# Linear attention on one core: the order of two low-part subtractions on VectorE in odd slots

## Chip, cores and metric

The kernel runs on one core of one Trainium2 chip. The metric is the device time of one execution in microseconds (us); shown are the median, the lowest and the highest of three runs. The engines are TensorE (PE in the rows; PEld is its load of stationary weights), VectorE (DVE), ScalarE (ACT), GpSimd (POOL) and SyncE (SP, which issues the DMAs).

## What is computed

The reference is a two-layer block over 2 sequences of 512 tokens with 512 features, in float32. The first layer is a linear attention with a feed-forward product and low-rank additions beside it; the second is a softmax attention with a gated feed-forward beside it. Only the linear attention is touched. It has 32 heads of 128 features:

```
qkv = silu(hidden_states @ qkv_w.T)
...
scores = einsum('bhnd,bhmd->bhnm', cq, ck) * diag_decay
intra = einsum('bhnm,bhmd->bhnd', scores, cv)
inter = einsum('bhnd,bhde->bhne', cq * q_decay, kv)
kv_next = kv * block_decay + einsum('bhnd,bhne->bhde', ck * k_decay, cv)
...
xf = xf * rsqrt(mean(xf * xf) + EPS)
gate = sigmoid(hidden_states @ gate_w.T)
return gate * (norm_w * xf) @ out_w.T
```

The recurrence over blocks of 32 tokens equals one causal product over the whole sequence, in which the score of token n against token m is weighted by a decay that depends on the head and on n - m. The kernel computes it in that form.

## The kernel before

**Three products for one.** To keep float32 precision, each operand of a matmul is split into a high part (rounded by ScalarE into the type that TensorE takes) and a low part (what is left, a subtraction on VectorE or GpSimd). The helper `mm3` (lines 45 to 49) then issues three matmuls, high by high (L47), high by low (L48) and low by high (L49). So in the trace every product of the kernel stands at one of these three lines, and is told apart by its tiles. In tensor names `_hi` and `_lo` are the parts.

**Pairs, slots and units.** `linear_attention` (line 388) takes the 32 heads two at a time: 16 pairs, `t` = 0 to 15. A pair has four slots, `u` = 0 to 3. One slot holds one unit `U` = 4t + u, which is one head of one sequence: even slots are the first head of the pair, odd slots the second; `u` = 0 and 1 are the first sequence, 2 and 3 the second. The values of both heads are projected together for half of a sequence in each slot, so a slot projects q and k for its own unit, and values that two units share: an even slot's half is kept in block `u // 2` of `v_hi` and `v_lo`, an odd slot's half in block 2.

**Order on each engine.** Each engine has its program written out by hand, in order, with semaphores between engines. Pair 0 is written out, and the others run in loops.
- TensorE (`slot`, line 744): the projections of q and k into `pQK`; the scores of the unit before (`scores`, line 712) into `pS`; the projection of the values into `pV`; the projection of the gate into `pG`; then `values` (line 724), the product of the decayed scores `pr` of the unit before with the values. From pair 1 on, slots 0 and 1 end with `output` (line 735), the output projection of the pair before.
- ScalarE (`slot`, line 568): Silu of q (L572) and of k (L574) into `qk`, `pr_hi` of the unit before (L558), `qk_hi` (L579), Silu of the values into `v` (L582), `v_hi` (L585), the gate's sigmoid (L588), then of the unit before the squares (L563) and `g_hi` (L566). In slot 2 it goes on with `o_hi` (L598) and the high part of the next weights (`w_hi`, L543), in slot 3 with those of the value weights (`wv_hi`, L550) and again `w_hi`.
- VectorE (`slot`, line 658): `earlier` (line 620) multiplies the scores of the unit before with the decay (`pr`, L627 to L630) and takes their low part in three pieces (`pr_lo`, L636); then `qk_lo` (L665), `v_lo` (L669), the gated value `gt` (L644, which waits for `values` of this slot), `g_lo` (L650), in slots 0 and 1 four additions of the output projection (`acc`, L656), and in odd slots a reduction (`sums`, L678) that belongs to the second layer.
- GpSimd (line 514): the low parts of the weights (`w_lo`, L377, three instructions; `wv_lo`, L385; `o_lo`, L522), sums of squares (L507) and differences (L512) for the second layer.

**What waits for the two subtractions.** `qk_lo` is one VectorE instruction over 128x1024 elements, `v_lo` one over 128x512. `scores` of the next slot waits for `qk_lo` (line 714), and ScalarE's Silu of q in the next slot, which overwrites `qk`, too (line 571). `values` waits for `pr_lo` and for `v_lo`, and here odd slots differ:

```
pe.wait_ge(pr_lo_done, 3 * U)
pe.wait_ge(v_lo_done, U + u % 2)
```

In an odd slot `values` needs the `v_lo` of the same slot; in an even slot that of the slot before is enough. ScalarE's Silu of the values in the next slot, which overwrites `v`, waits for `v_lo` as well (line 581). `v_lo` itself waits for `v_hi` of the slot (line 667), `qk_lo` for `qk_hi` (line 663).

Of the kernel before, what the change touches and what calls it, by code (L numbers as in the profile page):

```python
# [33 lines left out]
f32 = mybir.dt.float32  # L34
f32r = mybir.dt.float32r
ALU = mybir.AluOpType
# [15 lines left out]
def ge(engine, semaphore, value):  # L52

    if isinstance(value, int) and value <= 0:
        return
    engine.wait_ge(semaphore, value)
# [331 lines left out]
def linear_attention(nc, m, sem, w0_in, v0_in, o0_in, norm_w_in, slope_in, ahead_in, sw_in, sm_in):  # L388
# [4 lines left out]
    def sbuf(stack, name, shape, dtype=f32):  # L393
        return stack.enter_context(nc.sbuf_tensor(name, shape, dtype, align_bytes=LINE))
# [4 lines left out]
    with ExitStack() as ph:  # L399
# [8 lines left out]
        qk = sbuf(ph, "qk", [P, 2, SEQ])  # L408
        qk_hi = sbuf(ph, "qk_hi", [P, 2, SEQ], f32r)
        qk_lo = sbuf(ph, "qk_lo", [P, 2, SEQ], f32r)  # L410
        v = sbuf(ph, "v", [P, 2, 2 * HD])
        v_hi = sbuf(ph, "v_hi", [P, 3, 2, 2 * HD], f32r)
        v_lo = sbuf(ph, "v_lo", [P, 3, 2, 2 * HD], f32r)
# [22 lines left out]
        s_done = sem("s_done")  # L436
        v_done = sem("v_done")
        gate_done = sem("gate_done")
        pv_done = sem("pv_done")
        out_done = sem("out_done")  # L440
        qk_silu = sem("qk_silu")
        qk_hi_done = sem("qk_hi_done")
        qk_lo_done = sem("qk_lo_done")
# [6 lines left out]
        v_hi_done = sem("v_hi_done")  # L450
        v_lo_done = sem("v_lo_done")
# [12 lines left out]
        block = ph.enter_context(nc.Block())  # L464

        @block.sync
        def _(sp):
            sp.dma_start(slope[:], slope_in).then_inc(tab_loaded, 16)
            sp.dma_start(ahead[:], ahead_in).then_inc(tab_loaded, 16)
            sp.dma_start(norm_w[:], norm_w_in).then_inc(tab_loaded, 16)  # L470

            def weights(t, p):
                ge(sp, w_lo_done, 2 * t + p - 1)
                sp.dma_start(raw[:, p], w0_in[bass.ds(2 * t + p, 1)].rearrange("o p k n -> (o p) k n")).then_inc(w_loaded[p], 16)

            def chunk(c):
                ge(sp, sum_done, c)
                sp.dma_start(sw[:], sw_in[bass.ds(c, 1)].rearrange("o p k n -> (o p) k n")).then_inc(sums_loaded, 16)
                sp.dma_start(sm[:], sm_in[bass.ds(c, 1)].rearrange("o p k n -> (o p) k n")).then_inc(sums_loaded, 16)

            def pair(t, last=False):

                if not last:
                    weights(t + 1, 0)
                ge(sp, o_lo_done, t)
                sp.dma_start(raw_o[:], o0_in[bass.ds(t, 1)].rearrange("o p k n -> (o p) k n")).then_inc(o_loaded, 16)
                chunk(2 * t)
                if not last:
                    ge(sp, wv_lo_done, t + 1)
                    sp.dma_start(raw_v[:], v0_in[bass.ds(t + 1, 1)].rearrange("o p n -> (o p) n")).then_inc(wv_loaded, 16)  # L490
                    weights(t + 1, 1)
                chunk(2 * t + 1)

            pair(0)
            with sp.Fori(1, PAIRS - 1) as t:
                pair(t)
            pair(PAIRS - 1, last=True)
# [40 lines left out]
        def _(act):  # L538
# [13 lines left out]
            def earlier(U, u):  # L552

                for i, (a, z, _) in enumerate(PIECE):
                    ge(act, pr_done, 3 * (U - 1) + i + 1)
                    if i == 0:
                        ge(act, pv_done, U - 1)
                    nc.scalar.activation(pr_hi[:, a:z], pr[:, a:z], ACT.Copy).then_inc(pr_hi_done, 1)  # L558
# [59 lines left out]
        @block.vector  # L618
        def _(dve):
            def earlier(U, u):  # L620

                pp = (u - 1) % 2
                for i, (a, z, bank) in enumerate(PIECE):
                    dve.wait_ge(s_done, 3 * (U - 1) + i + 1)
                    ge(dve, pr_hi_done, 3 * (U - 2) + i + 1)
                    if i < 2:
                        ins = nc.vector.tensor_tensor(pr[:, a:z], bank, decay[:, pp, 0:z - a], ALU.mult)  # L627
                    else:
                        nc.vector.tensor_tensor(pr[:, a:a + 256], bank[:, 0:256], decay[:, pp, 0:256], ALU.mult)
                        ins = nc.vector.tensor_tensor(pr[:, a + 256:z], bank[:, 256:384], decay[:, pp, 0:128], ALU.mult)  # L630
                    ins.then_inc(pr_done, 1)
                for i, (a, z, bank) in enumerate(PIECE):
                    dve.wait_ge(pr_hi_done, 3 * (U - 1) + i + 1)
                    if i == 0:
                        ge(dve, pv_done, U - 1)
                    nc.vector.tensor_tensor(pr_lo[:, a:z], pr[:, a:z], pr_hi[:, a:z].bitcast(f32), ALU.subtract).then_inc(pr_lo_done, 1)  # L636

            def gated(U, t, u):
                v = (u - 1) % 4
                h = 2 * t + v % 2 if u > 0 else 2 * t - 1  # L640
                dve.wait_ge(pv_done, U)
                dve.wait_ge(sig_done, U)
                ge(dve, g_lo_done, U - 1)
                nc.vector.scalar_tensor_tensor(gt[:], pS[:, 3, :], norm_w[:, bass.ds(h, 1)], sig[:, v % 2, :],  # L644
                                               ALU.mult, ALU.mult).then_inc(gt_done, 1)

            def gated_low(U, u):
                v = (u - 1) % 4
                dve.wait_ge(g_hi_done, U)
                nc.vector.tensor_tensor(g_lo[:, v, :], gt[:], g_hi[:, v, :].bitcast(f32), ALU.subtract).then_inc(g_lo_done, 1)  # L650

            def add_out(t, b):

                for j in range(ST):
                    dve.wait_ge(out_done, 8 * (t - 1) + 4 * b + j + 1)
                    nc.vector.tensor_tensor(acc[:, b * ST + j, :], acc[:, b * ST + j, :], obank[j], ALU.add).then_inc(out_added, 1)  # L656

            def slot(t, u, first=False, outs=True):
                U = 4 * t + u
                if not first:  # L660
                    dve.wait_ge(decay_done, t if u == 0 else t + 1)
                    earlier(U, u)
                dve.wait_ge(qk_hi_done, U + 1)
                ge(dve, s_done, 3 * U)
                nc.vector.tensor_tensor(qk_lo[:], qk[:], qk_hi[:].bitcast(f32), ALU.subtract).then_inc(qk_lo_done, 1)  # L665
                block = u // 2 if u % 2 == 0 else 2
                dve.wait_ge(v_hi_done, U + 1)
                ge(dve, pv_done, U - 1)
                nc.vector.tensor_tensor(v_lo[:, block], v[:], v_hi[:, block].bitcast(f32), ALU.subtract).then_inc(v_lo_done, 1)  # L669
                if not first:  # L670
                    gated(U, t, u)
                    gated_low(U, u)
                if outs and u < 2:
                    add_out(t, u)
                if u % 2 == 1:
                    c = 2 * t + u // 2
                    dve.wait_ge(diff_done, c + 1)
                    nc.vector.tensor_reduce(sums[:, bass.ds(c, 1), :].rearrange("p o k -> p (o k)"), sw[:], AX.X, ALU.add,  # L678
                                            apply_absolute_value=True).then_inc(sum_done, 1)

            dve.wait_ge(tab_loaded, 48)
            dve.wait_ge(acc_zero, 2)
            for u in range(4):
                slot(0, u, first=(u == 0), outs=False)
            with dve.Fori(1, PAIRS) as t:
                for u in range(4):
                    slot(t, u)
            dve.wait_ge(decay_done, PAIRS)
            add_out(PAIRS, 0)
            earlier(UNITS, 0)  # L690
            gated(UNITS, PAIRS, 0)
            gated_low(UNITS, 0)
            add_out(PAIRS, 1)
# [956 lines left out]
```

## Time and profile before

| | |
|---|---|
| median of 3 runs | 2770.26 us (2768.62 to 2774.09) |
| the profiled execution | 2771.05 us, span 2769.2 us |
| mean granted TensorE clock | 0.991 |
| TensorE matmul busy | 2686.1 us (97% of the span) |
| VectorE busy | 1763.4 us (64%) |
| ScalarE busy | 1748.2 us (63%) |
| GpSimd busy | 649.4 us (23%) |

The span is the time from the first to the last instruction of the core, and the execution's own time is 1.85 us longer. Busy time is that in which an engine ran instructions; waits, branches and the issue of DMAs don't count. Matmuls overlap, so their start-to-start times are read rather than their durations. In rows of the timeline, a bracket at the end gives the idle time of the engine ahead of the instruction, and which instruction ended it.

### The profile page before, as it was taken

How to read it: one execution, taken by the hardware profiler on the slowest of the kernel's cores; microseconds unless marked ns; L12 is line 12 of the kernel's file. 1: busy time of each engine (PE TensorE's matmuls, PEld its weight loads, DVE VectorE, ACT ScalarE, POOL GpSimd, SP SyncE). 2: the span in 40 equal slices, each digit the busy share in tenths (PEclk: the TensorE clock that was granted, in tenths of full speed). 3: DMA queues.
4: the chain of work that ended last, by engine and by line, in shares of the span. 5: the costliest groups of instructions: out<-in, count | busy, mean ns of one | idle time of the engine just before them, and what ended most of it. 6: DMA issues, size and time to landing. Idle time of an engine off the chain costs nothing. (4 is left out here: it accounts for less than half of the span.)

```text
span 2769.2 us, 41402 instructions
## 1 busy us (share of the span) xinstructions
PE 2686.1 (97%) x14090; PEld 2299.9 (83%) x14090; DVE 1763.4 (64%) x2670; ACT 1748.2 (63%) x2614; POOL 649.4 (23%) x393
## 2 busy tenths in 40 slices
PE   8999999999999999978999999999999999998999
PEld 6888888888888888867888888888888888886777
DVE  4455555555555555556777777777777777775665
ACT  2665566666566666636777877777777877773332
POOL 4422233322233333321111111101111111103331
PEclk9999999999999999988999999999999999999999
DMA  2211111111111111010000000000000000003221
GB/s 114 98 47 53 58 48 48 58 58 58 58 58 58 58 58 58 18 60 8 32 30 30 30 30 29 1 30 30 30 30 30 30 30 30 0 23 107 91 91 45
DMA packets 40065, 128.40 MB, mean 46 GB/s; under 512 B 5281, under 2 KB 5409, under 8 KB 39649
## 3 DMA queue, kind: packets, MB, share of 16 engines
q1 hardware_dynamic: 40032, 128.00, 13.4%
q8 instruction: 17, 0.28, 0.0%
q14 instruction: 16, 0.12, 0.0%
HBM read 125.88 MB, written 2.10 MB: 46 GB/s over the span
## 5 line engine op out<-in xcount | busy, mean ns | idle before, releaser
L47 PE MATMUL pQK<-xT_hi,w_hi 128*128 128x512 f32 x1024 | 409.1, 399 | 4.3 <-DVE xT_lo L117 2.0
L49 PE MATMUL pQK<-xT_hi,w_lo 128*128 128x512 f32 x1024 | 401.6, 392 | 0.0
L48 PE MATMUL pQK<-xT_lo,w_hi 128*128 128x512 f32 x1024 | 400.5, 391 | 0.0
L47 PE MATMUL pV<-wv_hi,xT_hi 128*128 128x256 f32 x1024 | 292.8, 286 | 0.0
L49 PE MATMUL pV<-wv_hi,xT_lo 128*128 128x256 f32 x1024 | 289.6, 283 | 0.0
L48 PE MATMUL pV<-wv_lo,xT_hi 128*128 128x256 f32 x1024 | 289.5, 283 | 0.0
L507 POOL TENSOR_TENSOR sq_acc<-sq_acc,sq 128x512 f32<-128x512 f32 x64 | 82.7, 1292 | 779.7 <-ACT sq L563 779.7
L958 POOL TENSOR_TENSOR w_lo<-raw,w_hi 128x512 fp32r<-128x512 f32 x64 | 82.0, 1302 | 764.2 <-ACT w_hi L990 764.2
L47 PEld LDWEIGHTS pQK<-xT_hi,w_hi 128*128 128x128 f32 x1024 | 193.8, 189 | 42.4 <-issue 3.1
L49 PEld LDWEIGHTS pQK<-xT_hi,w_lo 128*128 128x128 f32 x1024 | 193.4, 189 | 41.6
L627 DVE TENSOR_TENSOR pr<-pS,decay 128x512 f32<-128x512 f32 (+1 forms) x128 | 73.9, 619 | 238.5 <-PE pS L49 236.3
L48 PEld LDWEIGHTS pQK<-xT_lo,w_hi 128*128 128x128 f32 x1024 | 194.1, 190 | 37.5
L48 PEld LDWEIGHTS pV<-wv_lo,xT_hi 128*128 128x128 f32 x1024 | 196.6, 192 | 2.8
L47 PEld LDWEIGHTS pV<-wv_hi,xT_hi 128*128 128x128 f32 x1024 | 196.1, 191 | 2.5
L1135 DVE SCALAR_TENSOR_TENSOR qkn<-qk,gqk,rst 128x512 f32<-128x512 f32 x128 | 90.5, 748 | 168.7 <-ACT rst L1031 168.7
L1020 ACT ACTIVATE sq<-qk 128x512 f32<-128x512 f32 x128 | 81.2, 635 | 182.5 <-DVE qk L1116 182.2
L49 PEld LDWEIGHTS pV<-wv_hi,xT_lo 128*128 128x128 f32 x1024 | 196.1, 191 | 0.0
L1011 ACT ACTIVATE pt_hi<-pS 128x512 fp32r<-128x512 f32 x256 | 131.5, 600 | 90.7 <-PE pS L1198 90.7
L47 PE MATMUL pS<-qk_hi 128*128 128x512 f32 (+3 forms) x512 | 179.1, 350 | 4.3 <-DVE pt_lo L1100 3.3
L49 PE MATMUL pS<-qk_hi,qk_lo 128*128 128x512 f32 (+3 forms) x512 | 182.6, 357 | 0.0
L48 PE MATMUL pS<-qk_lo,qk_hi 128*128 128x512 f32 (+3 forms) x512 | 181.9, 355 | 0.0
L47 PE MATMUL pS<-o_hi,g_hi 128*128 128x512 f32 x448 | 176.9, 395 | 4.9 <-issue 3.4
(220 smaller groups left out, 7228.6 us busy)
## 6 DMA issues: line engine op xcount, KB each, us to landing
raw<-in_w SPq DMA_DIRECT2D x32, 768.0 KB, 4.3
raw_v<-in_v SPq DMA_DIRECT2D x32, 512.0 KB, 5.1
raw_o<-in_o SPq DMA_DIRECT2D x32, 512.0 KB, 4.2
raw<-in_w SPq DMA_DIRECT2D x32, 512.0 KB, 5.8
sw<-in_sum_w SPq DMA_DIRECT2D x32, 336.0 KB, 2.9
sm<-in_sum_m SPq DMA_DIRECT2D x32, 336.0 KB, 3.3
acc<-in_fw SPq DMA_DIRECT2D x14, 512.0 KB, 3.6
acc<-in_fm SPq DMA_DIRECT2D x14, 512.0 KB, 4.4
```

The source lines that it names most:

```text
L47: nc.tensor.matmul(dst, a_hi, b_hi, start=first, stop=False)
L48: nc.tensor.matmul(dst, a_hi, b_lo, start=False, stop=False)
L49: return nc.tensor.matmul(dst, a_lo, b_hi, start=False, stop=last)
L507: nc.gpsimd.tensor_tensor(sq_acc[:, b, :], sq_acc[:, b, :], sq[:], ALU.add).then_inc(sq_added, 1)
L627: ins = nc.vector.tensor_tensor(pr[:, a:z], bank, decay[:, pp, 0:z - a], ALU.mult)
L958: ins = nc.gpsimd.tensor_tensor(w_lo[:, p, k], raw[:, p, k].rearrange("p (c n) -> p c n", c=DC), w_hi[:, p, k].bitcast(f32), ALU.subtract)
L1011: nc.scalar.activation(pt_hi[:, j, :], pS[:, j, :], ACT.Copy).then_inc(pt_hi_done, 1)
L1020: nc.scalar.activation(sq[:, k, :], qk[:, k, :], ACT.Square).then_inc(sq_done, 1)
L1135: nc.vector.scalar_tensor_tensor(qkn[:, k, :], qk[:, k, :], gqk[:, k:k + 1], rst[:, k, :], ALU.mult, ALU.mult).then_inc(qkn_done, 1)
```

## The change

In slots `u` = 1 and 3 VectorE issues `v_lo` ahead of `qk_lo`; in slots 0 and 2 the order stays. The two instructions, their operands and their semaphores are the same. They move into two functions.

```diff
+            def low_qk(U):
+                dve.wait_ge(qk_hi_done, U + 1)
+                ge(dve, s_done, 3 * U)
+                nc.vector.tensor_tensor(qk_lo[:], qk[:], qk_hi[:].bitcast(f32), ALU.subtract).then_inc(qk_lo_done, 1)
+
+            def low_v(U, block):
+                dve.wait_ge(v_hi_done, U + 1)
+                ge(dve, pv_done, U - 1)
+                nc.vector.tensor_tensor(v_lo[:, block], v[:], v_hi[:, block].bitcast(f32), ALU.subtract).then_inc(v_lo_done, 1)
+
             def slot(t, u, first=False, outs=True):
                 U = 4 * t + u
                 if not first:
                     dve.wait_ge(decay_done, t if u == 0 else t + 1)
                     earlier(U, u)
-                dve.wait_ge(qk_hi_done, U + 1)
-                ge(dve, s_done, 3 * U)
-                nc.vector.tensor_tensor(qk_lo[:], qk[:], qk_hi[:].bitcast(f32), ALU.subtract).then_inc(qk_lo_done, 1)
-                block = u // 2 if u % 2 == 0 else 2
-                dve.wait_ge(v_hi_done, U + 1)
-                ge(dve, pv_done, U - 1)
-                nc.vector.tensor_tensor(v_lo[:, block], v[:], v_hi[:, block].bitcast(f32), ALU.subtract).then_inc(v_lo_done, 1)
+                if u % 2 == 0:
+                    low_qk(U)
+                    low_v(U, u // 2)
+                else:
+                    low_v(U, 2)
+                    low_qk(U)
                 if not first:
                     gated(U, t, u)
                     gated_low(U, u)
```

## Rows read from the trace of the kernel before

**Rows 1.** The page: TensorE, VectorE and ScalarE over the whole span.

```profile
PE 2686.1 (97%) x14090; PEld 2299.9 (83%) x14090; DVE 1763.4 (64%) x2670; ACT 1748.2 (63%) x2614; POOL 649.4 (23%) x393
```

**Rows 2.** Windows, the linear attention and one pair: length, then busy by engine, clock, DMA.

```profile
80.00:1215.00 1135.00, 1116.63 (x6069) 975.99 (x6068) 622.02 (x858) 696.23 (x936) 354.27 (x217) 1.00 0.16 53
...
631.80:703.50 71.70, 70.67 (x385) 61.77 (x385) 39.34 (x54) 43.98 (x59) 22.90 (x14) 1.00 0.16 56
```

**Rows 3.** Who waited for whom, 80 to 1215 us: total us, times, longest us.

```profile
DVE v_lo L669 <- ACT v_hi L585: 24.9, 34, 0.8
...
PE pS L47 <- DVE v_lo L669: 14.4, 14, 1.0
```

**Rows 4.** Timeline of TensorE, slot 3 of pairs 0, 7 and 14: start, length, instruction.

```profile
127.50 0.47 PE L47 MATMUL pS<-pr_hi,v_hi 128*128 128x512 f32 x1 [0.96 <-issue]
...
627.98 0.39 PE L48 MATMUL pG<-xT_lo,w_hi 128*128 128x512 f32 x1
628.20 0.39 PE L49 MATMUL pG<-xT_hi,w_lo 128*128 128x512 f32 x1
629.62 0.50 PE L47 MATMUL pS<-pr_hi,v_hi 128*128 128x512 f32 x1 [1.03 <-DVE v_lo L669]
629.95 0.39 PE L48 MATMUL pS<-pr_lo,v_hi 128*128 128x512 f32 x1
...
1131.75 0.50 PE L47 MATMUL pS<-pr_hi,v_hi 128*128 128x512 f32 x1 [1.03 <-DVE v_lo L669]
```

**Rows 5.** Timeline of VectorE, the same slot 3 of pair 7.

```profile
623.50 4.33 DVE L636 TENSOR_TENSOR pr_lo<-pr,pr_hi 128x512 fp32r<-128x512 f32 x3
627.75 1.21 DVE L665 TENSOR_TENSOR qk_lo<-qk,qk_hi 128x1024 fp32r<-128x1024 f32 x1
628.88 0.68 DVE L669 TENSOR_TENSOR v_lo<-v,v_hi 128x512 fp32r<-128x512 f32 x1
631.80 0.75 DVE L644 SCALAR_TENSOR_TENSOR gt<-pS,norm_w,sig 128x512 f32<-128x512 f32 x1 [2.23 <-PE pS L49]
```

**Rows 6.** Timeline of ScalarE and GpSimd, the same slot.

```profile
626.51 0.64 ACT L585 ACTIVATE v_hi<-v 128x512 fp32r<-128x512 f32 x1
...
622.82 4.59 POOL L377 TENSOR_TENSOR w_lo<-raw,w_hi 128x512 fp32r<-128x512 f32 x3
633.26 1.30 POOL L507 TENSOR_TENSOR sq_acc<-sq_acc,sq 128x512 f32<-128x512 f32 x1 [5.85 <-ACT sq L563]
```

**Rows 7.** Timelines of TensorE and VectorE, slot 0 of pair 8, which follows.

```profile
637.10 0.39 PE L47 MATMUL pS<-qk_hi 128*128 128x512 f32 x1
...
639.78 2.72 DVE L636 TENSOR_TENSOR pr_lo<-pr,pr_hi 128x512 fp32r<-128x512 f32 x3
...
644.62 0.39 PE L47 MATMUL pS<-pr_hi,v_hi 128*128 128x512 f32 x1
```

**Rows 8.** Timeline of VectorE, slot 1 of pair 7, from the low parts on.

```profile
588.28 1.62 DVE L636 TENSOR_TENSOR pr_lo<-pr,pr_hi 128x512 fp32r<-128x512 f32 x3
590.00 1.23 DVE L665 TENSOR_TENSOR qk_lo<-qk,qk_hi 128x1024 fp32r<-128x1024 f32 x1
591.97 0.69 DVE L669 TENSOR_TENSOR v_lo<-v,v_hi 128x512 fp32r<-128x512 f32 x1 [0.74 <-ACT v_hi L585]
595.38 0.75 DVE L644 SCALAR_TENSOR_TENSOR gt<-pS,norm_w,sig 128x512 f32<-128x512 f32 x1 [2.72 <-PE pS L49]
```

**Rows 9.** Timelines of TensorE and ScalarE, slot 1 of pair 7 and the next.

```profile
593.22 0.39 PE L47 MATMUL pS<-pr_hi,v_hi 128*128 128x512 f32 x1
...
603.50 0.60 ACT L572 ACTIVATE qk<-pQK 128x512 f32<-128x512 f32 x1 [4.92 <-PE pQK L49]
...
606.02 0.39 PE L47 MATMUL pS<-qk_hi 128*128 128x512 f32 x1
```

**Rows 10.** Timeline of VectorE, slot 3 of the last pair.

```profile
1201.05 0.69 DVE L669 TENSOR_TENSOR v_lo<-v,v_hi 128x512 fp32r<-128x512 f32 x1 [0.74 <-ACT v_hi L585]
1204.35 0.75 DVE L644 SCALAR_TENSOR_TENSOR gt<-pS,norm_w,sig 128x512 f32<-128x512 f32 x1 [2.62 <-PE pS L49]
```

## The prediction

> **What bounds the kernel now.** I read the page first: TensorE is busy 97% of the span, VectorE and ScalarE less than two thirds each [rows 1]. Then the windows, to cut out the linear attention: TensorE is busy 1116.63 of 1135 us at full granted clock, and in one whole pair 70.67 of 71.70 us [rows 2]. So TensorE sets the pace, and a pair holds about 1.03 us in which it stands still. The list of waits says what for: 14 times, about 1 us each, TensorE waited for VectorE's `v_lo` [rows 3], and in the timeline a 15th such wait, at 127.50, has no releaser that the profile could name [rows 4]. No other wait of TensorE stands in the slots. The timeline places them: the 15 waits stand at 127.50, 199.22 and so on to 1131.75, one pair apart, all ahead of the first `values` matmul of slot 3 [rows 4]. These are pairs 0 to 14; the last pair has none. The reader is to see that one instruction in one slot of four is late, and that everything else in the stage is on time.
>
> **Why it is late there.** In slot 3 of pair 7 VectorE's three `pr_lo` pieces take 4.33 us [rows 5]; in slot 1 the same three take 1.62 us [rows 8]. GpSimd's three `w_lo` run from 622.82 to 627.41 beside the slow ones [rows 6], and slot 1 has no `w_lo` beside it. So `pr_lo` ends at 627.83, `qk_lo` follows at 627.75 (starts overlap by 0.08), `v_lo` at 628.88, and it ends at 629.56; TensorE goes on at 629.62 [rows 4, 5], 0.06 us later. ScalarE's `v_hi`, which `v_lo` needs, was done at 627.15 [rows 6]. In that slot VectorE itself is the late engine, and 1.13 us of `qk_lo` (627.75 to 628.88) stand ahead of the instruction that TensorE waits for. No one waits for this `qk_lo` soon: `scores` needs it at 637.10 [rows 7].
>
> **The price of one wait.** Without a wait matmuls of this size start 0.22 to 0.23 us apart (627.98, 628.20), so the first of `values` would start at 628.43 and the second at 628.65. They start at 629.62 and 629.95 [rows 4]: 1.19 and 1.30 us late. The second counts, since the pipeline has to fill again behind a wait. 15 such waits are 19.5 us, the most that this change can give.
>
> **The change part by part.**
>
> *Slot 3 of pairs 0 to 14, `v_lo` first.* `v_hi` (627.15) is there before `pr_lo` ends, so `v_lo` starts where `qk_lo` did, at 627.75, ends at 628.43, and releases TensorE at 628.49. The first matmul is then 0.06 us late, the second (0.33 us behind the first, as now) at 628.82, 0.17 us late instead of 1.30. Gain: 1.13 us a pair, 15 x 1.13 = 16.95 us. Bounds: from above, the residue vanishes and all 19.5 us are saved. From below, `v_lo` doesn't overlap the end of `pr_lo` and costs 0.1 us more: 15 x 0.1 = 1.5 us less, 15.5 us. I take 16.95, since `qk_lo` stands behind the same `pr_lo` in the row and started with the overlap.
>
> *Slot 3, `qk_lo` second.* It runs from about 628.35 to 629.56. VectorE's next instruction, `gt`, waits for `values`, which now ends some 1.13 us earlier than before, so `gt` starts at about 630.67 instead of 631.80 [rows 5]. 1.1 us of idle time remain between them. Cost nothing; were that cover gone, `gt` would be late by what `qk_lo` overhangs.
>
> *Slot 1 of all 16 pairs and slot 3 of the last, 17 slots.* Here `pr_lo` is fast and VectorE waits 0.74 us for `v_hi` [rows 8, 10]. Of the 34 waits on `v_hi` [rows 3] these are 17; the others are in even slots. In these slots the change adds a wait ahead of `qk_lo`: VectorE stands idle from 589.90 until `v_hi` is done, `v_lo` starts at 591.97 as now, and `qk_lo` moves from 590.00 to about 592.60, ending at 593.8. `v_lo` is no earlier, so TensorE gains nothing (`values` starts at 593.22 without a wait [rows 9]). Behind the wait are queued `qk_lo`, then `gt` at 595.38: 1.5 us to spare. Whoever needs `qk_lo` needs it later: ScalarE's Silu of q at 603.50, `scores` at 606.02 [rows 9]. In the last pair `qk_lo` ends at about 1202.9, ahead of `gt` at 1204.35 [rows 10]. Cost nothing.
>
> A rule of the Trainium skill speaks against this step: TensorE: Matmul & The Clock Gate, section "Architectural detail: the array is 16× 32×32, not 1× 128×128", calls VectorE's queue strictly first in, first out, so nothing can slip past an instruction that waits. The trace agrees where it can: VectorE idles 0.74 us ahead of `v_lo` and starts nothing behind it [rows 8]. With 1.5 us of slack behind the delayed `qk_lo` the rule makes no difference to the sum; its other outcome is the third rival.
>
> *What is moved past.* No DMA, no semaphore and no instruction of another engine moves; SP's and GpSimd's queues are as before. The number of VectorE instructions is the same.
>
> *What is late next.* Once TensorE runs on 1.13 us earlier, the next pair's slot 0 must keep up. There `pr_lo` is slow again, 2.72 us, to 642.50; `values` starts at 644.62 without a wait [rows 7]. That is 2.1 us of slack. Both engines' work follows `values` of slot 3 through `gt`, `g_hi` and `w_hi` on ScalarE, so it should move along; even if it stood still, 2.1 us cover 1.13. Slot 0's `v_lo` is not needed until the slot after. Then the whole pattern, 71.73 us long now, repeats with about 70.6 us.
>
> **The sum.** Against the profiled execution: 2771.05 - 16.95 = 2754.1 us. That run is 0.8 us above the median; from 2770.26 the same step gives 2753.3 us, 0.6% less. A measurement of this kernel can tell about 0.2%, or 5.5 us, from no change.
>
> **Rivals.**
>
> *1. The next piece is caught too.* `v_lo` starts earlier, closer to GpSimd's `w_lo`. In slot 3 three `pr_lo` pieces cost 4.33 us beside `w_lo` instead of 1.62 [rows 5, 8], 0.9 us more a piece. If `v_lo` paid that, it would end at about 629.33, and 0.23 us a pair would be left, 3 us in all: 2767 us, the same. For: `pr_lo` in the same slot pays it. Against: `w_lo` is over at 627.41, 0.34 us before `v_lo` starts, and GpSimd then does nothing until 633.26 [rows 6]. Chance 0.03.
>
> SBUF — State Buffer, section "Who interferes with whom", of the Trainium skill says that a VectorE instruction with two SBUF inputs and a GpSimd instruction that reads SBUF exclude each other, and whichever issues first holds the other up until it is done. By that rule `v_lo` is held only if a GpSimd instruction still runs at 627.75. The trace agrees that none does.
>
> *2. Half is given back.* Slot 0 or 1 finds something that doesn't move along with TensorE, and a wait of some 0.55 us appears there: 15 x 0.55 = 8.2 us lost again, 2762 us, still faster. For: only 1.03 us of 71.70 are idle, so all else is close behind. Against: the 2.1 us of slack in slot 0 and no wait of TensorE in any other slot [rows 3, 7]. Chance 0.03.
>
> *3. Slower: `qk_lo` held behind the new wait.* In the 17 slots with a wait for `v_hi` the delay of 2.6 us passes to `gt`, from there to `g_lo`, the additions of the output, and the `scores` of slot 2, which wait for them. Were all of it on the path, 17 x 2.6 = 44 us less the 17 gained: 2797 us. It decides only if `qk_lo` ends after `gt` could start at 595.38, 1.5 us later than I reckon, and each microsecond beyond that must also outlast what idle time the additions have ahead of `scores` at 606.02 [rows 8, 9]. Chance 0.02.
>
> *4. The change isn't what it says*: the order in the built program is as before, or TensorE's wait was for `pr_lo` and not for `v_lo`. Then 2770 us. The rows name `v_lo`, and `pr_lo` is over 1.73 us before it. Chance 0.01.
>
> **How the numbers follow.** The forecast has 0.91. Its range: a gain of 19.5 to 15.5 us from the median gives 2750.8 to 2754.8, and the three runs of before reach 1.6 us below and 3.8 us above their median, so 2749.2 to 2758.5. It holds over 8 in 10 alone, so it isn't widened to the rivals. Faster: forecast and rival 2, 0.94. Same: rivals 1 and 4, 0.04. Slower: 0.02.
>
> **What would show it.** Right: in slot 3 of pairs 0 to 14 `v_lo` stands directly behind `pr_lo`, the wait of `values` for it shrinks from 1.03 us to 0.1 or goes, a pair measures 70.6 us, and the stage is 17 us shorter with the rest unchanged. In slot 1 VectorE idles some 2 us ahead of `v_lo`, and `gt` starts as soon as `values` ends. Wrong: a `v_lo` much longer than 0.69 us (rival 1), new TensorE waits in slots 0 or 1 (rival 2), a `gt` that starts late behind `qk_lo` (rival 3), or a stage shorter by something that no slot 3 shows.

## The result and the profile after

The kernel after takes 2752.85 us (median of 6 runs, 2751.16 to 2757.49), the kernel before beside it 2770.52 us (6 runs). The ratio is 0.9936 with a 95% interval of 0.9925 to 0.9947: 17.7 us less. The forecast was 2753.3 us.

TensorE's waits for `v_lo` [rows 3, 4] are gone: between 80 and 1190 us the list of waits has none of TensorE's matmuls left. What remains is 0.3 us a pair in front of a weight load (columns: total us, times, longest):

```profile
PEld pS L47 <- DVE v_lo L666: 4.3, 14, 0.3
```

The windows of the kernel after, for the stage up to the last slot and for one pair, in the columns of [rows 2]:

```profile
80.00:1187.60 1107.60, 1107.60 (x6033) 969.69 (x6033) 612.65 (x845) 693.19 (x931) 352.72 (x216) 1.00 0.16 54
...
619.32:689.92 70.60, 70.60 (x385) 61.78 (x384) 39.23 (x56) 43.99 (x60) 22.92 (x14) 1.00 0.16 57
```

A pair is 70.60 us long, and TensorE is busy in all of it. Slot 3 of pair 6 on VectorE, GpSimd and TensorE answers to [rows 4 to 6]:

```profile
544.45 4.33 DVE L636 TENSOR_TENSOR pr_lo<-pr,pr_hi 128x512 fp32r<-128x512 f32 x3
548.71 0.68 DVE L666 TENSOR_TENSOR v_lo<-v,v_hi 128x512 fp32r<-128x512 f32 x1
549.31 1.21 DVE L661 TENSOR_TENSOR qk_lo<-qk,qk_hi 128x1024 fp32r<-128x1024 f32 x1
551.62 0.75 DVE L644 SCALAR_TENSOR_TENSOR gt<-pS,norm_w,sig 128x512 f32<-128x512 f32 x1 [1.10 <-PE pS L49]
...
543.78 4.59 POOL L377 TENSOR_TENSOR w_lo<-raw,w_hi 128x512 fp32r<-128x512 f32 x3
...
549.16 0.39 PE L49 MATMUL pG<-xT_hi,w_lo 128*128 128x512 f32 x1
549.44 0.50 PE L47 MATMUL pS<-pr_hi,v_hi 128*128 128x512 f32 x1
549.78 0.40 PE L48 MATMUL pS<-pr_lo,v_hi 128*128 128x512 f32 x1
```

`pr_lo` is as slow as before and `w_lo` as long. Only the order behind them differs: `v_lo` follows at once, ends at 549.39, and TensorE goes on at 549.44. Without any wait the second matmul of `values` would start two spacings behind 549.16, at 549.61; it starts at 549.78, 0.17 us late in place of 1.30. This rest doesn't show as idle time, since the matmul ahead, 0.39 us long from 549.16, covers it. `qk_lo` is done 1.10 us before `gt` can start. Slot 1 of pair 7 answers to [rows 8]:

```profile
579.86 1.62 DVE L636 TENSOR_TENSOR pr_lo<-pr,pr_hi 128x512 fp32r<-128x512 f32 x3
583.54 0.69 DVE L666 TENSOR_TENSOR v_lo<-v,v_hi 128x512 fp32r<-128x512 f32 x1 [2.06 <-ACT v_hi L585]
584.15 1.22 DVE L661 TENSOR_TENSOR qk_lo<-qk,qk_hi 128x1024 fp32r<-128x1024 f32 x1
586.96 0.75 DVE L644 SCALAR_TENSOR_TENSOR gt<-pS,norm_w,sig 128x512 f32<-128x512 f32 x1 [1.58 <-PE pS L49]
```

VectorE now idles 2.06 us ahead of `v_lo` where it idled 0.74, `qk_lo` starts 4.29 us behind the start of `pr_lo` in place of 1.72 [rows 8], and 1.58 us of idle time remain ahead of `gt`.

**Where the span's 19.4 us come from.** The profiled execution of after (2751.62 us, span 2749.8) is 19.4 us shorter than that of before, 2.5 more than the slots explain. Three marks in the timelines tell the parts: the first `gt`, and two waits in the tail, behind the last slot. First those of the kernel before:

```profile
98.67 0.75 DVE L644 SCALAR_TENSOR_TENSOR gt<-pS,norm_w,sig 128x512 f32<-128x512 f32 x1 [2.61 <-PE pS L49]
...
1210.85 0.50 PE L47 MATMUL pS<-qk_hi 128*128 128x512 f32 x1 [1.04 <-DVE acc L656]
...
1222.23 0.67 PE L47 MATMUL pS<-o_hi,g_hi 128*128 128x512 f32 x1 [3.41 <-issue]
```

The same three of the kernel after:

```profile
98.18 0.75 DVE L644 SCALAR_TENSOR_TENSOR gt<-pS,norm_w,sig 128x512 f32<-128x512 f32 x1 [1.48 <-PE pS L49]
...
1193.44 0.50 PE L47 MATMUL pS<-qk_hi 128*128 128x512 f32 x1 [1.04 <-DVE acc L656]
...
1203.39 0.53 PE L47 MATMUL pS<-o_hi,g_hi 128*128 128x512 f32 x1 [3.41 <-issue]
```

The first mark is 0.49 us earlier before any slot 3 has run; 0.44 us of it stand already at GpSimd's `kern_lo`, which starts at 30.18 us in place of 30.62, ahead of the first slot. At the second the lead is 17.41 us, so the pairs gave 16.92. At the third it is 18.84: in the tail before, TensorE's granted clock fell to 0.76 for that stretch, and in the tail after it stood at 1.00 (last section). Another 0.6 us come later. The 0.49, 1.43 and 0.6 us lie where the change touches nothing.

### The profile page after: what moved, and what is told of

The parts are those of the page before. It is cut to its first block and busy times, and to the rows that moved or that the text cites. A ratio compares the mean times of both kernels' runs of the same rounds, so it can differ in the third digit from the quotient of the medians.

```text
span 2749.8 us, 41402 instructions
## 1 busy us (share of the span) xinstructions
PE 2683.6 (98%) x14090; PEld 2299.0 (84%) x14090; DVE 1761.2 (64%) x2670; ACT 1748.2 (64%) x2614; POOL 649.5 (24%) x393
```

## The experiments

Nine kernels, each timed in five rounds beside the kernel before; the kernel after stands in the first row of the table. The pair length is the spacing of ScalarE's `decay` rows (L593 before), which come once a pair. The ratios are to the kernel before, with 95% intervals. In the diffs, lines that don't bear on the argument are left out, among them declarations of semaphores.

| run | median, us | before, us | ratio | pair, us |
|---|---|---|---|---|
| after | 2752.85 | 2770.52 | 0.9936 (0.9925 to 0.9947) | 70.61 |
| `v_lo` first in slot 3 alone | 2752.55 | 2770.53 | 0.9937 (0.9923 to 0.9950) | 70.62 |
| `v_lo` first in slot 1 alone | 2770.84 | 2770.53 | 0.9999 (0.9990 to 1.0008) | 71.73 |
| `v_lo` first in all slots | 2754.01 | 2770.99 | 0.9940 (0.9926 to 0.9953) | 70.62 |
| half of `qk_lo` ahead | 2763.38 | 2770.53 | 0.9969 (0.9957 to 0.9981) | 71.20 |
| one and a half `qk_lo` ahead | 2783.11 | 2769.42 | 1.0048 (1.0034 to 1.0062) | 72.46 |
| two `qk_lo` ahead | 2807.62 | 2770.53 | 1.0130 (1.0114 to 1.0145) | 72.99 or 74.57 |
| short `w_lo`, order of before | 2751.03 | 2770.99 | 0.9933 (0.9919 to 0.9947) | 70.43 |
| early difference, order of before | 2751.26 | 2770.99 | 0.9934 (0.9920 to 0.9947) | 70.43 |
| early difference, order of after | 2751.53 | 2770.99 | 0.9930 (0.9917 to 0.9944) | 70.43 |

**Slot 3 alone.** Against the kernel after:

```diff
-                if u % 2 == 0:
+                block = u // 2 if u % 2 == 0 else 2
+                if u == 3:
+                    low_v(U, block)
                     low_qk(U)
-                    low_v(U, u // 2)
                 else:
-                    low_v(U, 2)
                     low_qk(U)
+                    low_v(U, block)
```

> v_lo goes first in slot 3 alone; slot 1 keeps the order of before. Theory (the gain is VectorE's qk_lo taken out from ahead of v_lo in slot 3 of 15 pairs, and nothing else): the whole gain, some 2753 us, ratio to before 0.9936; in slot 1 v_lo starts where it does now behind an idle time of 0.74 us. Rival (slot 1 has a part in the gain, or loses some by the longer wait ahead of qk_lo): more than 3 us off 2753 on either side.

2752.55 us: the whole gain.

**Slot 1 alone.** The same edit with one line different:

```diff
+                if u == 1:
```

> v_lo goes first in slot 1 alone. Theory: no change, 2770.5 us, with TensorE's 15 waits of about 1.03 us in slot 3 as before, VectorE idle some 2.06 us ahead of v_lo in slot 1 and gt of slot 1 at the same place behind values. Rival (the new wait ahead of qk_lo in slot 1 is passed on): up to 16 x 2.6 = 42 us slower. Rival (slot 1 has a part in the gain): below 2767.

2770.84 us: no change. The waits of TensorE are those of before, and in slot 1 VectorE waits as in the kernel after without handing it on. The list of waits and two rows of VectorE's timeline:

```profile
PE pS L47 <- DVE v_lo L666: 14.4, 14, 1.0
...
591.00 0.69 DVE L666 TENSOR_TENSOR v_lo<-v,v_hi 128x512 fp32r<-128x512 f32 x1 [2.06 <-ACT v_hi L585]
...
594.42 0.75 DVE L644 SCALAR_TENSOR_TENSOR gt<-pS,norm_w,sig 128x512 f32<-128x512 f32 x1 [1.58 <-PE pS L49]
```

So the change in slot 1 is neither of use nor of harm.

**All slots.** Against the kernel after:

```diff
-                if u % 2 == 0:
-                    low_qk(U)
-                    low_v(U, u // 2)
-                else:
-                    low_v(U, 2)
-                    low_qk(U)
+                low_v(U, u // 2 if u % 2 == 0 else 2)
+                low_qk(U)
```

> v_lo goes first in all four slots. Theory: the order doesn't matter in slots 0 to 2, where values either needs the v_lo of the slot before or finds VectorE waiting for v_hi anyway: 2753 us, as the kernel after. In slot 2 qk_lo ends some 1.5 us before gt, in slot 0 it ends some 1.5 us before gt. Rival (qk_lo behind a wait for v_hi is late for gt in slot 2 or 0): slower than the kernel after by over 5 us.

2754.01 us, and pairs of 70.62 us. In slots 0 and 2, too, `gt` still waits 1.6 us for `values`. So the order matters in slot 3 and in no other.

**The dose: how much stands ahead of `v_lo`.** Half of `qk_lo`, against the kernel after; `half_qk(U, 0)` subtracts the q part alone (128x512), `half_qk(U, 1)` the k part:

```diff
-                else:
+                elif u == 1:
                     low_v(U, 2)
                     low_qk(U)
+                else:
+                    half_qk(U, 0)
+                    low_v(U, 2)
+                    half_qk(U, 1)
```

> The kernel after, but in slot 3 half of qk_lo (128x512, the q part) stands ahead of v_lo and the other half behind it. Theory (TensorE's wait grows by what stands ahead of v_lo, microsecond for microsecond): a 128x512 subtraction takes 0.60 us from start to start, so 15 x 0.60 = 9 us above the kernel after: 2762 us, and a wait of about 0.5 us ahead of values. Rival (any delay up to some threshold is hidden, or the loss is a fixed cost of a wait however short): 2753 or 2770.

Twice `qk_lo`, against the kernel before:

```diff
+                if u == 3:
+                    nc.vector.tensor_tensor(qk_lo[:], qk[:], qk_hi[:].bitcast(f32), ALU.subtract).then_inc(again_done, 1)
+                    dve.wait_ge(again_done, t + 1)
                 nc.vector.tensor_tensor(qk_lo[:], qk[:], qk_hi[:].bitcast(f32), ALU.subtract).then_inc(qk_lo_done, 1)
```

> The kernel before, with qk_lo of slot 3 issued twice in a row, the second waiting for the first. Theory: some 1.2 us more ahead of v_lo in slot 3 of 15 pairs, 18 us above before: 2789 us, and TensorE's wait grows from 1.03 to some 2.2 us; the last pair, where v_lo waits for v_hi, hardly changes. Rival (something else sets the start of values in slot 3, or slack elsewhere takes it up): less than 10 us above before.

The run with half came out as expected by the theory (2763.38 us, interval of the ratio 2759 to 2765). The run with two did not: 37 us above before where 18 were expected, although the waits had about the length expected, 2.29 us for 2.2. Two windows of one pair each, and two of the first 6.8 us behind a wait, show what came on top (last columns: granted clock, DMA share, GB/s):

```profile
202.60:277.20 74.60, 72.33 (x384) 63.10 (x384) 39.70 (x55) 44.10 (x59) 22.39 (x14) 0.98 0.16 54
277.20:350.20 73.00, 70.71 (x384) 61.78 (x384) 40.57 (x56) 43.99 (x59) 22.90 (x14) 1.00 0.16 55
...
202.60:209.40 6.80, 6.75 (x26) 5.79 (x27) 2.89 (x3) 3.28 (x4) 2.44 (x2) 0.75 0.22 88
277.20:284.00 6.80, 6.73 (x33) 5.80 (x34) 2.89 (x4) 3.77 (x5) 2.94 (x2) 1.00 0.22 89
```

Both stretches follow a wait of the same length. In one the granted clock is 0.75 and TensorE gets 26 matmuls done, in the other 1.00 and 33. The slow pair is 1.6 us longer. Between the first and the last of the 15 waits 10 of 14 pairs are slow, and the stretch behind the last wait is longer by 1.6 us too: 15 x 1.26 + 11 x 1.6 = 36.5 us, against 37.1 measured. To tell this from a cost of the second `qk_lo` itself, one and a half of it, against the run with two:

```diff
-                    nc.vector.tensor_tensor(qk_lo[:], qk[:], qk_hi[:].bitcast(f32), ALU.subtract).then_inc(again_done, 1)
+                    nc.vector.tensor_tensor(qk_lo[:, 0], qk[:, 0], qk_hi[:, 0].bitcast(f32), ALU.subtract).then_inc(again_done, 1)
```

> The kernel before, with the q part of qk_lo (128x512) of slot 3 issued once more ahead of the whole. Theory (each wait costs what stands ahead of v_lo, and TensorE's clock falls behind some waits once they are as long as the 2.29 us of the run with qk_lo twice, where pairs take 72.99 us or 74.57): a wait of about 1.75 us, 15 x 0.7 = 10.5 us above before, 2781 us, if the granted clock stays at 1.00 in all pairs, and pairs of 72.4 us; some pairs of 74.0 us and up to 17 us more, 2798 us, if it falls already here. Rival (the second qk_lo costs more than its duration by itself, whatever the clock): every pair is longer by the same amount above 0.7 us.

2783.11 us, 13.7 above before (9.4 to 17.2 by the interval), all pairs alike at 72.46 us, granted clock 1.00 in the stage. By the pairs it is 15 x 0.73 = 11 us, as expected without a fall of the clock. The waits of the three runs, half, one and a half, and two:

```profile
PE pS L47 <- DVE v_lo L673: 6.9, 14, 0.5
```

```profile
PE pS L47 <- DVE v_lo L673: 24.5, 14, 1.8
```

```profile
PE pS L47 <- DVE v_lo L673: 32.0, 14, 2.3
```

From the start of what stands ahead to the start of `v_lo` the timelines have 0, 0.61, 1.13, 1.85 and 2.39 us (after, half, before, one and a half, two). Above the pair without any wait, 70.43 us (last three rows of the table), the pairs are longer by 0.18, 0.77, 1.30, 2.03 and 2.56 us (the last in pairs at full clock). The difference is 0.16 to 0.18 us every time: a wait here costs what stands ahead of `v_lo` plus that, and none of the five doses was free.

**Why VectorE is late: GpSimd's `w_lo`, cut short.** In [rows 5, 6] the three pieces of `pr_lo` and of `w_lo` are merged into one row each. Read one by one, the last two of each in the same slot of the kernel before are:

```profile
624.07 1.76 POOL L377 TENSOR_TENSOR w_lo<-raw,w_hi 128x512 fp32r<-128x512 f32 x1
624.60 1.65 DVE L636 TENSOR_TENSOR pr_lo<-pr,pr_hi 128x384 fp32r<-128x384 f32 x1
625.80 1.61 POOL L377 TENSOR_TENSOR w_lo<-raw,w_hi 128x512 fp32r<-128x512 f32 x1
626.18 1.65 DVE L636 TENSOR_TENSOR pr_lo<-pr,pr_hi 128x384 fp32r<-128x384 f32 x1
```

Both `pr_lo` pieces end 0.42 us behind the `w_lo` that was running when they started (626.25 behind 625.83, 627.83 behind 627.41), and the last `w_lo` ends 1.16 us behind the `pr_lo` ahead of it (627.41 behind 626.25), as if the two engines took turns. To test whether `w_lo` is what slows `pr_lo`, this run leaves out all but 32 columns of one of the three weight blocks in `w_lo` of each next pair's first head.

```diff
                 if not last:
-                    split_low0(nc, m, pool, 2 * t + 2, 0)
+                    pool.wait_ge(w_hi_done, 2 * t + 3)
+                    nc.gpsimd.tensor_tensor(w_lo[:, 0, 2, 3, 0:32], raw[:, 0, 2, 384:416], w_hi[:, 0, 2, 3, 0:32].bitcast(f32), ALU.subtract).then_inc(w_lo_done, 1)
```

> The kernel before, with GpSimd's w_lo for the first head of the next pair cut to 32 columns (the rest of that low part stays that of pair 0 and is left out). Theory (slot 3 is late because GpSimd's w_lo slows VectorE's pr_lo there): pr_lo in slot 3 takes some 1.62 us in place of 4.33, VectorE waits for v_hi as in slot 1, the 15 waits of TensorE are gone, 19.5 us less: 2751 us with the order of before. Rival (pr_lo is slow there for another reason): pr_lo stays at 4.3 us and the time at 2770.

2751.03 us with the order of before. Slot 3 on VectorE now reads like slot 1, a 128x384 piece of `pr_lo` takes 0.55 us, and `w_lo` is 0.24 us long:

```profile
543.05 1.62 DVE L637 TENSOR_TENSOR pr_lo<-pr,pr_hi 128x512 fp32r<-128x512 f32 x3
544.77 1.23 DVE L666 TENSOR_TENSOR qk_lo<-qk,qk_hi 128x1024 fp32r<-128x1024 f32 x1
546.73 0.69 DVE L670 TENSOR_TENSOR v_lo<-v,v_hi 128x512 fp32r<-128x512 f32 x1 [0.74 <-ACT v_hi L586]
...
542.39 0.24 POOL L526 TENSOR_TENSOR w_lo<-raw,w_hi 128x32 fp32r<-128x32 f32 x1
```

**The same without leaving anything out: an earlier difference on GpSimd.** Against either kernel:

```diff
                 square(4 * t + 1, 0)
+                difference(2 * t + 1)
                 square(4 * t + 2, 0)
                 pool.wait_ge(o_hi_done, t + 1)
                 nc.gpsimd.tensor_tensor(o_lo[:], raw_o[:], o_hi[:].bitcast(f32), ALU.subtract).then_inc(o_lo_done, 1)
-                difference(2 * t + 1)
```

With the order of before on VectorE:

> The kernel before, with GpSimd's second difference of a pair (L512, 1.65 us) issued one square earlier, in the idle time of slots 1 and 2, so that w_lo in slot 3 starts and ends 1.6 us earlier; VectorE's order is that of before. Theory: two of the three pr_lo pieces meet w_lo instead of three, pr_lo ends 1.0 to 1.5 us earlier, and most of the 15 waits go: 2751 to 2755 us. Rival (the slowing isn't a matter of when the two meet): 2770.

With the order of after:

> The kernel after with the same earlier difference. Theory: v_lo of slot 3 then ends before TensorE can use it, the last 0.17 us a pair go too, 15 x 0.17 = 2.5 us below the kernel after: 2750.3 us, no wait of PE or PEld for v_lo left. Rival (the residue isn't VectorE's lateness, or the earlier difference meets other work in slot 2): 2753 or more.

2751.26 and 2751.53 us. The rows are GpSimd's and VectorE's with the order of before:

```profile
540.79 4.26 POOL L377 TENSOR_TENSOR w_lo<-raw,w_hi 128x512 fp32r<-128x512 f32 x3
...
543.06 2.87 DVE L636 TENSOR_TENSOR pr_lo<-pr,pr_hi 128x512 fp32r<-128x512 f32 x3
545.86 1.21 DVE L665 TENSOR_TENSOR qk_lo<-qk,qk_hi 128x1024 fp32r<-128x1024 f32 x1
546.99 0.68 DVE L669 TENSOR_TENSOR v_lo<-v,v_hi 128x512 fp32r<-128x512 f32 x1
```

`w_lo` ends at 545.05, `pr_lo` takes 2.87 us in place of 4.33, and even with `qk_lo` ahead `v_lo` is in time. Neither of the two kernels has a wait of TensorE or its weight loads for `v_lo` left, and their pairs are 70.43 us, 0.18 shorter than in the kernel after. That is 2.7 us over 15 pairs; by their times alone (1.3 to 1.6 us below the kernel after, with intervals that overlap) the gain over it isn't settled. With this order on GpSimd the change under study has nothing left to give.

## Why the prediction held, and what it missed

- *The place.* The prediction put the gain into slot 3 of pairs 0 to 14 and nothing into slot 1. The runs with one slot alone show this: 2752.55 and 2770.84 us.
- *The price of one wait.* 1.30 us a pair was read off the start of the second matmul [rows 4]. The pairs without a wait are 70.43 us, those of before 71.73: 1.30. The reason given, a pipeline that has to fill again, isn't what the rows show: they show the second weight load starting late (last section). The upper bound of 19.5 us is what the three runs without the wait gained, 19.5 to 20.0.
- *The gain.* 1.13 us a pair, 16.95 us, was forecast; the marks give 16.92 for the 15 pairs, and the pair went from 71.73 to 70.61. The residue was put at 0.17 us and is 0.16 to 0.18. The medians alone, 17.7 us apart with an interval of 14.7 to 20.8, wouldn't tell 16.95 from 19.5; the pairs do.
- *The wait added in slot 1.* Forecast to cost nothing with 1.5 us to spare ahead of `gt`; VectorE idles 2.06 us, 1.58 us are left ahead of `gt`, and the run with slot 1 alone is no slower. `qk_lo` moved back with the wait and did not slip past it. The Trainium skill states this strict order of VectorE's queue in TensorE: Matmul & The Clock Gate, section "Architectural detail: the array is 16× 32×32, not 1× 128×128"; the trace agrees. Rival 3 had the mechanism, but not the slack.
- *Rival 1.* `v_lo` takes 0.68 us right behind `pr_lo`; GpSimd's `w_lo` was over by then (548.37 against 548.71). That `w_lo` slows `pr_lo`, an inference in the prediction, is now shown by cutting and by moving it. The rule of the Trainium skill in SBUF — State Buffer, section "Who interferes with whom", has one of the two blocked for the other's whole instruction. The trace agrees: read one by one, a piece of `pr_lo` ends 0.42 us behind the `w_lo` ahead of it, and a `w_lo` 1.16 us behind the piece of `pr_lo` ahead of it.
- *Rival 2.* No new wait appeared; the next slots moved along whole.
- *Rival 4.* `pr_lo` is 4.33 us long as before, and TensorE follows the earlier `v_lo`: the wait was for `v_lo`.
- *What missed.* The rest of the program was expected unchanged. In the profiled executions it differs by 2.5 us, of which 1.4 are TensorE's clock in the tail. The medians, 17.7 us apart, are less touched by it.
- *My expectation of the run with two `qk_lo`* missed by 19 us: I took the cost of a wait as its length at any length.

## What to carry to other kernels

Where one engine is busy throughout, list its few waits, read at the releaser what stands ahead of the instruction waited for, and see what of that isn't needed soon and can move behind it: here the gain was the length of what moved, times the number of waits. Then ask why the releaser was late; here another engine's subtraction, moved ahead of two of its other instructions, removed the same wait without touching the order. Delaying `qk_lo` behind a wait in slot 1 was free here because the next instruction on VectorE waited longer anyway, and because the engines that need `qk_lo` need it later still [rows 9].

## What the runs showed of the hardware

**A wait delays the weight loads too.** First the weight loads of the first two matmuls of `values` behind the wait (before), then the two matmuls and the second load where there is no wait (early difference, order of before):

```profile
629.62 0.19 PEld L47 LDWEIGHTS pS<-pr_hi,v_hi 128*128 128x128 f32 x1 [1.45 <-DVE v_lo L669]
629.72 0.19 PEld L48 LDWEIGHTS pS<-pr_lo,v_hi 128*128 128x128 f32 x1
```

```profile
547.99 0.39 PE L47 MATMUL pS<-pr_hi,v_hi 128*128 128x512 f32 x1
548.00 0.19 PEld L48 LDWEIGHTS pS<-pr_lo,v_hi 128*128 128x128 f32 x1
548.22 0.39 PE L48 MATMUL pS<-pr_lo,v_hi 128*128 128x512 f32 x1
```

Without a wait the second load starts 0.01 us behind the first matmul, and the second matmul 0.23 us behind it. With the wait the first load begins only with its matmul (629.62), the second load comes 0.10 us behind that, and the second matmul 0.33 us behind the first [rows 4]. This 0.10 us and the 0.06 us from the end of `v_lo` to TensorE's start are about the 0.16 to 0.18 us that every wait costs on top. No run tested the load by itself as the cause.

**A long wait can cost more than its length.** Behind 11 of the 15 waits of 2.2 to 2.3 us TensorE's granted clock fell, from 2.4 to 1.2 GHz for part of the time. The run with two `qk_lo`, the same two matmuls of the next projection behind a wait, with a fall and without:

```profile
205.62 0.63 PE L48 MATMUL pQK<-xT_lo,w_hi 128*128 128x512 f32 x1
206.05 0.63 PE L49 MATMUL pQK<-xT_hi,w_lo 128*128 128x512 f32 x1
...
279.51 0.39 PE L48 MATMUL pQK<-xT_lo,w_hi 128*128 128x512 f32 x1
279.73 0.39 PE L49 MATMUL pQK<-xT_hi,w_lo 128*128 128x512 f32 x1
```

The starts are 0.43 us apart in the one and 0.22 in the other. Each fall cost 1.6 us on top of the wait. Behind waits of up to 1.8 us none was seen in 15 pairs a run. The run with 1.8 us was timed on another chip than the one with 2.29; that the chips differ in this was not tested.

**The same wait doesn't always bring the fall.** In the tail TensorE waits 2.25 us for `pr_lo` in both kernels and in the other nine. Windows of the stretch behind it, before and then after:

```profile
1215.00:1222.20 7.20, 3.58 (x12) 3.10 (x12) 2.28 (x3) 1.11 (x2) 1.27 (x1) 0.76 0.00 0
```

```profile
1197.80:1203.40 5.60, 2.16 (x13) 1.92 (x13) 2.09 (x2) 1.11 (x2) 1.26 (x1) 1.00 0.00 0
```

The clock was 0.76 in the one and 1.00 in the other, worth 1.4 us between two single executions of code that the change doesn't touch. Of the eleven profiled executions six had a granted clock of 0.50 to 0.68 over the twelve matmuls behind this wait, and five had 1.00. The chip alone doesn't decide it: on one and the same chip the clock fell in the runs with half and with two `qk_lo`, and not in the two runs with one slot alone. What does decide it stays open.
